# Edge sort of a two-layer graph attention kernel: running counts summed in PSUM, one-hots stored column-innermost, permutation and node tiles beside the look-ups

## The chip, the core and the metric

One Trainium2 chip, one core. A core has a matrix engine (PE, whose loads of stationary operands are shown as PEld), a vector engine (DVE), a scalar engine (ACT), a general engine (POOL) and SP, which only issues transfers; each has its own queue of instructions and works through it in order. Matrix products read SBUF and write PSUM, which has eight banks of 512 f32 values a partition. The metric is the device time of one execution in microseconds (us).

## The reference

3125 nodes of 256 features, 50000 edges (src, dst), sorted by dst, to which a loop of its own is added for the first 625 nodes only. Two layers of graph attention and, beside them, a token mixer and a mixture of experts:

```python
loops = jnp.arange(625)
src = jnp.concatenate([edge_index[0], loops])
dst = jnp.concatenate([edge_index[1], loops])
h = (x @ W).reshape(n, heads, ch)
e = leaky_relu((h * a_src).sum(-1)[src] + (h * a_dst).sum(-1)[dst], 0.2)
w = exp(e - segment_max(e, dst)[dst])
alpha = w / segment_sum(w, dst)[dst]
out = segment_sum(h[src] * alpha[:, :, None], dst)
...
xn = layernorm(x)
x = x + gnn(xn) + mix(xn)
x = x + ffn(layernorm(x))
```

The kernel doesn't rely on the given order of the edges. It sorts them itself by blocks of 128 destinations, so that both edge layers can gather the rows of one block after another. The change lies in this sort.

## The kernel before

`build` calls `sort_phase`, then an edge layer, the step between, a second edge layer with the mixer, and the experts. All of the change is in `sort_phase`. It is written out by hand, a program for each engine with semaphores between; the order of an engine's instructions is the order in the text.

The 50625 edges lie as 128 partitions x EC = 400 columns. A key dst is split in hi (which of NT = 25 blocks of 128 nodes) and lo (the node in the block). Columns go in chunks of CH = 20 and quads of QUAD = 4. The stages:

1. Counting (L381 to 390; PE L678 to 686; ACT L604 to 608). For each chunk DVE makes `on_hi` (which of 25 blocks, 500 elements) and `on_lo` (which of 128, 2560 elements, each column's 128 values side by side). For each of its 20 columns PE multiplies the two: 128 x 25 counts for each lo and hi, in `ps_cnt`. ACT copies them into `cnt`, with the columns innermost.
2. Sums (L392 to 414). DVE adds `cnt` up to totals, PE makes prefixes over the partitions (L688, 689), DVE turns them into the first slot of each block (`first`, `begin`, `blk`), and then scans each of the 25 blocks over 400 columns (`upto`, L405). ACT rounds `upto` to f16 (`coarse`), DVE subtracts it for the remainder (`fine`, in the memory of `cnt`, L414).
3. Look-ups (PE `pair` L697, `look_up` L712; ACT L636 to 643; DVE L416 to 428). The keys were written to memory and come back along the free dimension (`lo_b`), DVE turns them into one-hots with the keys on the partitions (`on_loT`, printed as on_lo, L420). PE's `pair(q)` makes for the four columns of a quad which edges of a column share a lo; ACT's relu (L641) makes `same` of it. `look_up(q)` then adds for each column three products of 25 columns in `ps_cnt`: keys by coarse, keys by fine, same by on_hi. DVE's `read_spot(n)` picks and adds (L425, L428), which gives the slot of each edge, `spot`. Beside it DVE does `nodes(n)` (weights, statistics of the node rows, roots), PE `weights(q)` and ACT `prepare(q)`, small products that fold the attention and mixer weights, at fixed quads.
4. Permutation (L499 to 513; PE L783 to 794). DVE splits all spots in lane and tile and makes for each of the 400 columns a stationary one-hot of 128 (`at_lane`, times the source node, L511) and a moving one of 420 (`at_tile`, L513), in a ring of 8. PE adds their product up in `ps_src`: the sorted list of sources. Between them, every 16 columns, PE takes one of 25 tiles of node rows: `turn_node(t)` (two transposes, L769) and `node_product(t)` (L778, two products of 328 columns in f32). ACT copies the transposes (`xnT`, L664), normalises a later tile (L646) and copies three outputs (L655 to 657). SP writes them to `table1`.
5. Marks: 50 more such pairs (L530, L532, PE L800) for the ends of the blocks, and a short tail up to the gathers of the first edge layer.

`spot` needs all counts, the placing needs spots, and the gathers need the whole list.

## Time and profile before

| | us |
|---|---|
| median of 3 runs | 2333.94 (2331.91 to 2334.95) |
| the profiled execution, its own time | 2338.52 |
| its span | 2336.8 |
| of the span: sort up to the first gather | 480 |
| PE, DVE, ACT, POOL busy over the span | 1636, 1440, 673, 990 |

The profile is of one execution. A timeline row gives the start in us from the span's start, the duration in us, engine, line, operation, output and inputs with shape, how many instructions it stands for, and in brackets the idle time of the engine ahead of it with what ended it. Names are those of the memory that is written, so `fine` appears as cnt, `on_loT` as on_lo, and `at_lane`, `at_tile` as upto. The ends of PE's products are modelled and neighbours overlap; its rate is read from the starts. DVE's and ACT's neighbours overlap by about 0.1 us too.

### The profile page before, as it was taken

What the parts mean: (1) busy time and instruction counts of PE and PEld (TensorE: products, weight loads), DVE (VectorE), ACT (ScalarE), POOL (GpSimd) and SP (SyncE); (2) the same over time, 40 slices, a digit from 0 to 9 for tenths busy, and PEclk for the clock granted to TensorE, in tenths of its full rate; (3) what the DMA queues carried; (4) which work ended last, traced back from release to release, by engine and by line L of the source; (5) the groups of instructions that cost most, each with busy time, mean ns of one, the idle gap of its engine ahead of it and who ended that gap; (6) DMA issues with size and microseconds to landing.
All of it is one profiled execution on the core that took longest, in us unless ns stands there. A gap on an engine that the chain in (4) does not pass through costs nothing. (4 is left out here: it accounts for less than half of the span.)

```text
span 2336.8 us, 30199 instructions
## 1 busy us (share of the span) xinstructions
PE 1636.0 (70%) x7854; PEld 1030.0 (44%) x7854; DVE 1439.7 (62%) x4226; ACT 673.4 (29%) x2135; POOL 990.0 (42%) x986
## 2 busy tenths in 40 slices
PE   1179788605777777674635888988987880699996
PEld 1068333203443444442422455655655550666654
DVE  8965999925777777777215556466555465532322
ACT  2246111004466456544310011112111110123332
POOL 0010000057777777740047777556555200045553
PEclk9999999856678667767655878888977975589998
DMA  2043001134444444440154545344434308223332
GB/s 73 0 141 109 26 30 42 35 116 122 124 123 125 141 123 125 141 60 3 38 175 135 172 131 142 102 118 131 124 95 120 47 2 277 59 46 59 53 56 30
DMA packets 116983, 220.46 MB, mean 94 GB/s; under 512 B 30830, under 2 KB 79580, under 8 KB 113628
## 3 DMA queue, kind: packets, MB, share of 16 engines
q0 software_dynamic: 51584, 125.44, 22.6%
q1 hardware_dynamic: 45814, 71.65, 9.2%
q10 hardware_dynamic: 19430, 21.51, 2.8%
q8 instruction: 72, 1.18, 0.2%
q14 instruction: 83, 0.68, 0.1%
HBM read 190.98 MB, written 28.47 MB: 94 GB/s over the span
## 5 line engine op out<-in xcount | busy, mean ns | idle before, releaser
L904 POOL DMA_INDIRECT rows_h<-table,src_col x840 | 832.7, 991 | 870.3 <-POOLq L123 509.8
L1192 PE MATMUL ps_o<-rows_h,to_dst 128*128 128x260 f32 (+1 forms) x1680 | 626.3, 495 | 153.8 <-DVE acc L1048 81.1
L1048 DVE TENSOR_TENSOR acc<-acc,ps_o 128x260 f32 (+1 forms) x840 | 355.2, 423 | 271.3 <-PE ps_o L1192 220.3
L1192 PEld LDWEIGHTS ps_o<-rows_h,to_dst 128*128 128x128 f32 x1680 | 345.1, 234 | 326.7 <-issue 189.2
L1098 ACT ACTIVATE rows_h<-rows_h 128x64 f32<-128x64 f32 x1260 | 301.7, 332 | 0.0
L1030 DVE TENSOR_SCALAR to_dst<-iota_row,dst_col,weight 128x128 f32<-128x128 f32 x420 | 142.9, 354 | 21.2 <-issue 14.8
L790 PE MATMUL ps_src<-upto 128*128 128x420 f16 x400 | 124.9, 343 | 38.1 <-DVE upto L513 5.1
L1811 POOL DMA_INDIRECT out<-y_out,into_i x56 | 88.2, 1575 | 110.7 <-DVE y_out L1952 93.9
L513 DVE TENSOR_SCALAR upto<-tile,order 128x420 f16<-128x420 f16 x400 | 129.9, 325 | 0.0
L1024 DVE TENSOR_SCALAR to_dst<-iota_row,dst_col 128x128 f32<-128x128 f32 x420 | 118.3, 294 | 18.3 <-issue 14.3
L511 DVE TENSOR_SCALAR upto<-iota,lo,src_mid 128x128 f16<-128x128 f16 x400 | 123.8, 310 | 0.0
L1803 POOL DMA_INDIRECT by_run<-routed_rows,from_i x56 | 55.2, 987 | 139.2 <-DVEq L1934 122.4
L1952 DVE TENSOR_SCALAR y_out<-y_sum,by_run 128x256 f32<-128x256 f32 x56 | 19.9, 354 | 144.7 <-DMA out<-y_out,into_i 96.5
L2056 PE MATMUL ps_xt<-ffn_w,xgT 128*128 x224 | 108.2, 606 | 0.7 <-ACT xgT L1984 0.7
L1451 ACT ACTIVATE mix_gT<-ps_up,mix_b_col 128x512 f32<-128x512 f32 (+1 forms) x56 | 36.0, 643 | 243.1 <-PE ps_up L1543 243.1
L1543 PE MATMUL ps_up<-mix_hnT,mix_w 128*128 128x512 f32 (+1 forms) x224 | 105.0, 594 | 0.0
L1554 PE MATMUL ps_dn<-mix_w,mix_gT 128*128 128x256 f32 x400 | 101.3, 396 | 0.0
L1992 ACT ACTIVATE hT<-ps_xt,ffn_b_col 128x128 f32<-128x128 f32 x224 | 64.2, 369 | 126.6 <-PE ps_xt L2066 126.5
L1124 PE MATMUL ps_ed<-ed,to_edge 128*128 x420 | 57.0, 188 | 55.9 <-issue 55.2
L790 PEld LDWEIGHTS ps_src<-upto 128*128 128x128 f16 x400 | 38.5, 96 | 123.0 <-DVE upto L511 101.0
L1554 PEld LDWEIGHTS ps_dn<-mix_w,mix_gT 128*128 128x128 f32 x400 | 78.4, 199 | 30.0 <-issue 20.6
L1124 PE MATMUL ps_run<-ed,to_edge 128*128 x420 | 49.4, 179 | 53.5 <-issue 52.7
(479 smaller groups left out, 2486.8 us busy)
## 6 DMA issues: line engine op xcount, KB each, us to landing
dst_b<-dst_row SPq DMA_DIRECT2D x24, 1120.0 KB, 6.5
rows_h<-table,src_col POOLq DMA_INDIRECT x840
cnt<-lo_row SPq DMA_DIRECT2D x20, 640.0 KB, 3.9
ffn_w<-in_L_ffn_W ACTq DMA_DIRECT2D x2, 4096.0 KB, 29.8
mix_xg<-xn_rows ACTq DMA_DIRECT2D x12, 514.0 KB, 4.2
table<-on_lo SPq DMA_DIRECT2D x25, 130.0 KB, 2.0
table<-tabrow SPq DMA_DIRECT2D x25, 129.0 KB, 2.3
xn_rows<-by_run SPq DMA_DIRECT2D x5, 642.5 KB, 4.6
```

The costliest lines, as they stand in the source:

```text
L511: dve.tensor_scalar(at_lane[:, y, :], iota16[:], lane[:, j:j + 1], src_mid[:, j:j + 1], ALU.is_equal, ALU.mult).then_inc(S["lane_set"], 1)
L513: dve.tensor_scalar(at_tile[:, y, :], tile16[:], tile_n[:, j:j + 1], None, ALU.is_equal).then_inc(S["tile_set"], 1)
L790: pe.matmul(ps_src[:, 0:TILES], at_lane[:, j % RING, :], at_tile[:, j % RING, :], start=j == 0, stop=j == EC - 1).then_inc(S["placed"], 1)
L904: pool.indirect_dma_start(rows[:, t % ROWS, :], None, table, bass.IndirectOffsetOnAxis(k["src_col"][:, t:t + 1], 0)).then_inc(gathered[t / ...
L1024: dve.tensor_scalar(to_dst[:, t % RING, :], iota_row[:], k["dst_col"][:, t:t + 1], None, ALU.is_equal).then_inc(S["to_dst_set"], 1)
L1030: dve.tensor_scalar(to_dst[:, t % RING, :], iota_row[:], k["dst_col"][:, t:t + 1], weight[:, c % 2, t % K, :], ALU.is_equal, ALU.mult).the ...
L1048: dve.tensor_tensor(at, at, ps_o[t % OUTS][:, 0:W], ALU.add).then_inc(S["added"], 1)
L1098: last_ = act.activation(msg, msg, ACT.Copy, scale=rows[:, z, C + h:C + h + 1])
L1124: last_ = pe.matmul(ps_ed[:, i * H * 3:(i + 1) * H * 3], to_edge[:, i * P:(i + 1) * P], ed3[:, bass.ds(blocks[j], 1)].rearrange("p o h w - ...
L1192: pe.matmul(ps_o[t % OUTS][:, 0:W], to_dst[:, t % RING, :], rows[:, t % ROWS, :], start=True, stop=True).then_inc(S["summed"], 1)
L1554: last = pe.matmul(dn[i // 2][:, i % 2 * C:(i % 2 + 1) * C], self.gT[:, f % 2, i * P:(i + 1) * P], self.w2[:, f, :], start=False, stop=f = ...
L2056: last = pe.matmul(ps_u[:, 0:ED], xgT[:, i % 2, c * P:(c + 1) * P], w1[:, bass.ds(e * CC + c, 1), :].rearrange("p o n -> p (o n)"), start= ...
```

## The change

- Counting: `on_lo` is laid out with the 20 columns of a chunk innermost; DVE compares against `number`, a table of 128 x 20 that POOL writes once, so that all operands run in steps of one. The stationary operand of a product now takes every 20th element. The product of the e-th column of a half chunk (HALF = 10 columns) covers the outputs of all later columns of that half too: 250, 225, ... 25 columns wide, with the same `on_hi` repeated. PSUM thus holds running counts within a half; ACT copies them as they lie, in f16, into `before`.
- Sums: DVE sums only the 40 halves (1000 elements) instead of scanning 400 columns: `in_half`, `until`, `carry_in`, split in `carry16` and `carry_fine`.
- Look-ups: four products a column instead of three: `carry16`, `carry_fine`, `before` of the preceding column (not for the first of a half), `same`.
- Permutation: it runs beside the look-ups. DVE's `place(n)` comes three chunks behind `read_spot`, makes the lanes of 20 columns with two operations on 2560 elements, and 20 tiles one by one; the ring of tiles has 28. Spots are split every three chunks. PE places 80 columns behind its look-ups, four after each quad.
- Nodes: from quad 46 on, every second quad, a transpose of a node tile, and in the quad between its product; the copies of ACT stand between its relus. `nodes`, `weights` and `prepare` come at earlier chunks and quads.
- The writes of tables, rows and weights go from SP's queue to POOL's. Buffers that shared memory now have their own.

```diff
-        on_lo = sb("on_lo", [P, 2, CH, P], F16)
-        cnt, upto = sb("cnt", [P, NT, EC]), sb("upto", [P, NT, EC + 1])
+        on_lo = sb("on_lo", [P, 2, P, CH], F16)
+        number = sb("number", [P, P, CH], F16)
+        before_flat = sb("before", [P, EC * NT], F16)
+        carry16, carry_fine = sb("carry16", [P, HALVES, NT], F16), sb("carry_fine", [P, HALVES, NT], F16)
-        RING = 8
+        RING, LANES, BEHIND = 28, 2, 3
...
-                    dve.tensor_tensor(on_lo[:, n % 2], iota16[:].unsqueeze(1).to_broadcast([P, CH, P]),
-                                      lo16[:, cols].unsqueeze(2).to_broadcast([P, CH, P]), ALU.is_equal).then_inc(S["lo_set"], 1)
+                    dve.tensor_tensor(on_lo[:, n % 2], number[:], lo16[:, cols].unsqueeze(1).to_broadcast([P, P, CH]),
+                                      ALU.is_equal).then_inc(S["lo_set"], 1)
...
-                link(dve.tensor_reduce(total[:], cnt[:], AX.X, ALU.add))
+                link(dve.tensor_copy(in_half, before[:].rearrange("p (a e) h -> p h a e", e=HALF)[:, :, :, HALF - 1]))
+                link(dve.tensor_tensor_scan(until.rearrange(flat), resets.rearrange(flat), in_half.rearrange(flat), 0.0, ALU.mult, ALU.add))
+                link(dve.tensor_copy(total[:], until[:, :, HALVES - 1]))
+                own.did(dve.tensor_tensor(carry_in, until, in_half, ALU.subtract))
...
-                for h in range(NT):
-                    dve.tensor_tensor_scan(upto[:, h, 1:EC + 1], ones_e, cnt[:, h, :], upto[:, h, 0:1],
-                                           ALU.mult, ALU.add).then_inc(S["upto_set"], 1)
...
-                    dve.tensor_tensor(fine[:, hs, :], upto[:, hs, :], coarse[:, hs, :], ALU.subtract).then_inc(S["fine_set"], 1)
+                link(dve.tensor_tensor(carry_in, carry_in, begin[:].unsqueeze(2).to_broadcast([P, NT, HALVES]), ALU.add))
+                link(dve.tensor_copy(carry16[:], by_half))
+                dve.tensor_tensor(carry_fine[:], by_half, carry16[:], ALU.subtract).then_inc(S["carry_in_set"], 1)
...
-                for j in range(EC):
...
-                    dve.tensor_scalar(at_lane[:, y, :], iota16[:], lane[:, j:j + 1], src_mid[:, j:j + 1],
-                                      ALU.is_equal, ALU.mult).then_inc(S["lane_set"], 1)
-                    dve.tensor_scalar(at_tile[:, y, :], tile16[:], tile_n[:, j:j + 1], None, ALU.is_equal).then_inc(S["tile_set"], 1)
+                def place(n):
+                    y, cols = n % LANES, slice(n * CH, (n + 1) * CH)
+                    if n >= LANES:
+                        dve.wait_ge(S["placed"], (n - LANES + 1) * CH)
+                    link(dve.tensor_tensor(at_lane[:, y], number[:], lane16[:, cols].unsqueeze(1).to_broadcast([P, P, CH]), ALU.is_equal))
+                    dve.tensor_tensor(at_lane[:, y], at_lane[:, y], src16[:, cols].unsqueeze(1).to_broadcast([P, P, CH]),
+                                      ALU.mult).then_inc(S["lane_set"], 1)
+                    for j in range(n * CH, (n + 1) * CH):
+                        if j >= RING:
+                            dve.wait_ge(S["placed"], j - RING + 1)
+                        dve.tensor_scalar(at_tile[:, j % RING, :], tile16[:], tile_n[:, j:j + 1], None, ALU.is_equal).then_inc(S["tile_set"], 1)
+                for n in range(CHUNKS):
+                    if n >= BEHIND:
+                        place(n - BEHIND)
+                    read_spot(n)
+                    if n + 2 < CHUNKS:
+                        turn_keys(n + 2)
+                    if n % BEHIND == BEHIND - 1 or n == CHUNKS - 1:
+                        spots(n // BEHIND * BEHIND, n + 1)
+                    nodes(n)
+                for n in range(CHUNKS - BEHIND, CHUNKS):
+                    place(n)
...
+                def node(q):
+                    if q == NODE0 - 2:
+                        act.wait_ge(S["norm_set"], 1)
+                        normed(0)
+                        normed(1)
+                    t, turn = divmod(q - NODE0, 2)
+                    if turn == 0 and 0 <= t < NT:
+                        act.wait_ge(S["turned"], t + 1)
+                        act.activation(xnT[:, t % 2].rearrange("p c n -> p (c n)"), ps_tot[:, 0:C], ACT.Copy).then_inc(S["xnT_set"], 1)
+                        if t + 2 < NT:
+                            normed(t + 2)
+                    if turn == 0 and 1 <= t <= NT:
+                        outputs(t - 1)
...
-                        last_ = pe.matmul(ps_cnt[n % 2][:, e * NT:(e + 1) * NT], on_lo[:, n % 2, e, :], on_hi[:, n * CH + e, :],
-                                          start=True, stop=True)
+                        at = e % HALF
+                        later = HALF - at
+                        last_ = pe.matmul(ps_cnt[n % 2][:, e * NT:(e + later) * NT].rearrange("p (x h) -> p x h", h=NT), on_lo[:, n % 2, :, e],
+                                          on_hi[:, n * CH + e, :].unsqueeze(1).to_broadcast([P, later, NT]), start=at == 0, stop=at == HALF - 1)
...
-                        pe.matmul(at, keys(c), coarse[:, :, c], start=True, stop=False)
-                        pe.matmul(at, keys(c), fine[:, :, c], start=False, stop=False)
+                        pe.matmul(at, keys(c), carry16[:, c // HALF, :], start=True, stop=False)
+                        pe.matmul(at, keys(c), carry_fine[:, c // HALF, :], start=False, stop=False)
+                        if c % HALF:
+                            pe.matmul(at, keys(c), before[:, c - 1, :], start=False, stop=False)
                         last_ = pe.matmul(at, same[:, q % PAIRS, e, :], on_hi[:, c, :], start=False, stop=True)
...
+                late = (BEHIND + 1) * CH
                 for q in range(EC // QUAD):
                     if q + 1 < EC // QUAD:
                         pair(q + 1)
                     look_up(q)
                     weights(q)
+                    node(q)
+                    for j in range(q * QUAD - late, (q + 1) * QUAD - late):
+                        if j >= 0:
+                            place(j)
```

How the instructions stand on the engines is plainest at the nodes. PE, before, in the permutation: the placing products in runs (L790), with a node's transposes (L769) and its product (L778, the name ps_n is ps_cnt):

```order
L721 MATMUL ps_n<-cnt,on_lo 128x25
L722 MATMUL ps_n<-on_hi,same 128x25
L790 MATMUL ps_src<-upto 128x420 x9
L769 MATMUL ps_lo<-ident,by_run 128x128 x2
L790 MATMUL ps_src<-upto 128x420 x6
L778 MATMUL ps_n<-gat_w,on_lo 128x328 x2
```

The last look-up stands ahead of all placing, and sixteen placing products come with each node.

PE, of the change, at quad 46 and the start of quad 47 (L723 and L727 are the pairing, L740 to 744 the look-up of one column, L784 the transposes, L814 the placing):

```order
L740 MATMUL ps_n<-carry_1,on_lo 128x25
L741 MATMUL ps_n<-carry_fine,on_lo 128x25
L743 MATMUL ps_n<-before,on_lo 128x25
L744 MATMUL ps_n<-on_hi,same 128x25
L784 MATMUL ps_tot<-ident,by_run 128x128 x2
L814 MATMUL ps_src<-at_tile,at_lane 128x420 x4
L723 MATMUL ps_lo<-not_after,ident_1 128x512
L727 MATMUL ps_lo<-on_lo 128x128 x4
L740 MATMUL ps_n<-carry_1,on_lo 128x25
```

The transposes, four placing products and a pairing now stand ahead of the look-up of quad 47. ACT, before, after all look-ups, for one node:

```order
L664 ACTIVATE on_lo<-ps_lo 128x256
L646 ACTIVATE by_run<-by_run,nbias,rstd 128x256
L655 ACTIVATE on_lo<-ps_n 128x260
L656 ACTIVATE ed_0<-ps_n 128x4
L657 ACTIVATE on_hi<-ps_n 128x64
```

Nothing of the look-ups stands between these.

ACT, of the change, for two quads with a node (L683 is the relu of the look-ups):

```order
L683 ACTIVATE same<-ps_lo 128x512
L673 ACTIVATE xnT<-ps_tot 128x256
L652 ACTIVATE by_run<-by_run,nbias,rstd 128x256
L661 ACTIVATE tabrow<-ps_small 128x260
L662 ACTIVATE ed_0<-ps_small 128x4
L663 ACTIVATE qk<-ps_small 128x64
L683 ACTIVATE same<-ps_same 128x512
```

The five operations of a node stand between the relu of one quad and that of the next. DVE, of the change, one chunk while the node rows' statistics last (L511, L512 and L517 are `place`, L428 and L431 `read_spot`, L423 `turn_keys`):

```order
L511 TENSOR_TENSOR at_lane<-number,lo_1 128x2560
L512 TENSOR_TENSOR at_lane<-at_lane,src_1 128x2560
L517 TENSOR_SCALAR at_tile<-tile_1,order 128x420 x20
L428 TENSOR_TENSOR picked<-ps_n,on_hi 128x500
L431 TENSOR_REDUCE spot<-picked 128x20
L423 TENSOR_SCALAR on_lo<-lo_b,iota_col 128x2560
L450 BN_STATS halves<-by_run 128x6 x5
```

The placing of a chunk stands ahead of the reading of a later one on DVE.

## Rows read from the trace of the kernel before

**Rows 1.** Stretches: length, then busy PE, PEld, DVE, ACT, POOL (instructions), PEclk, DMA.
```profile
11.73:78.32 66.59, 13.14 (x380) 11.73 (x380) 66.59 (x40) 19.40 (x20) 0.00 (x0) 1.00 0.12 36
78.32:128.28 49.96, 1.75 (x24) 1.55 (x24) 46.50 (x40) 10.39 (x6) 0.00 (x0) 1.00 0.16 40
128.28:236.21 107.93, 100.63 (x1722) 85.28 (x1722) 59.38 (x110) 63.15 (x112) 10.51 (x20) 1.00 0.34 117
236.21:423.40 187.19, 150.99 (x546) 60.48 (x547) 187.02 (x807) 35.49 (x122) 0.00 (x0) 0.98 0.10 32
423.40:449.42 26.02, 21.05 (x56) 5.59 (x55) 25.63 (x115) 0.57 (x3) 0.00 (x0) 0.80 0.18 62
```
**Rows 2.** Timeline in the counting, one chunk and the next (start, duration).
```profile
15.06 0.67 DVE L385 TENSOR_TENSOR on_hi<-iota,hi 128x500 f16<-128x500 f16 x1
...
15.29 0.69 PE L684 MATMUL ps_n<-on_hi,on_lo 128*128 128x25 f16 x20 [4.02 <-DVE on_lo L387]
...
15.65 2.82 DVE L387 TENSOR_TENSOR on_lo<-iota,lo 128x2560 f16<-128x2560 f16 x1
...
18.38 0.67 DVE L385 TENSOR_TENSOR on_hi<-iota,hi 128x500 f16<-128x500 f16 x1
```
**Rows 3.** Timeline of DVE, two operations with one source.
```profile
169.31 0.88 DVE L420 TENSOR_SCALAR on_lo<-cnt,iota_col 128x2560 f16<-128x2560 f16 x1
...
464.74 0.95 DVE L574 TENSOR_SCALAR by_run<-by_run 35x1536 f32<-35x1536 f32 x1
```
**Rows 4.** Timeline of PE, first look-up product, and one column in the middle.
```profile
129.33 0.59 PE L703 MATMUL ps_lo<-not_after,ident 128*128 128x512 f16 x1 [37.41 <-DVE on_lo L420]
...
155.51 0.21 PE L720 MATMUL ps_n<-coarse,on_lo 128*128 128x25 f16 x1
155.54 0.23 PE L721 MATMUL ps_n<-cnt,on_lo 128*128 128x25 f16 x1
155.59 0.20 PE L722 MATMUL ps_n<-on_hi,same 128*128 128x25 f16 x1
155.63 0.38 PE L703 MATMUL ps_same<-not_after,ident 128*128 128x512 f16 x1
```
**Rows 5.** Instructions on the tile mark (duration in ns min/median/max).
```profile
L805 PEld LDWEIGHTS ps_n<-ident,mark x4: 267/289/289, 450.1 to 450.6; 128*105 128x105 f32 x4
```
**Rows 6.** Timeline of DVE in the sums.
```profile
80.19 10.57 DVE L393 TENSOR_REDUCE total<-cnt 128x25 f32<-128x10000 f32 x1 [1.87 <-ACT cnt L606]
...
93.50 23.66 DVE L405 TENSOR_TENSOR_SCAN upto<-ones_t,upto,cnt 128x400 f32<-128x400 f32 x25
...
117.37 10.87 DVE L414 TENSOR_TENSOR cnt<-upto,coarse 128x2005 f16<-128x2005 f32 x5
```
**Rows 7.** Timeline of DVE in the look-ups, from one chunk's reading to the small work.
```profile
168.00 0.68 DVE L425 TENSOR_TENSOR upto<-ps_n,on_hi 128x500 f32<-128x500 f32 x1 [1.75 <-PEq L727]
...
170.10 1.07 DVE L446 BATCH_NORM_STATS2 halves<-by_run 128x6 f32<-128x256 f32 x3
```
**Rows 8.** Timeline of PE and ACT in the permutation, a node's product and transposes.
```profile
290.37 1.32 PE L778 MATMUL ps_n<-gat_w,on_lo 128*128 128x328 f32 x4
...
291.52 3.62 PE L790 MATMUL ps_src<-upto 128*128 128x420 f16 x10
...
294.99 0.38 PE L769 MATMUL ps_same<-ident,by_run 128*128 128x128 f32 x2
...
295.27 2.65 PE L790 MATMUL ps_src<-upto 128*128 128x420 f16 x6
...
295.40 0.38 ACT L664 ACTIVATE on_lo<-ps_same 128x256 f32<-128x256 f32 x1 [3.11 <-PE ps_same L769]
...
295.68 0.59 ACT L646 ACTIVATE by_run<-by_run,nbias,rstd 128x256 f32<-128x256 f32 x1
...
299.08 0.39 ACT L655 ACTIVATE on_lo<-ps_n 128x260 f32<-128x260 f32 x1 [2.81 <-PE ps_n L778]
299.37 0.17 ACT L656 ACTIVATE ed<-ps_n 128x4 f32<-128x4 f32 x1
```
**Rows 9.** The gathers' group on the page (busy, mean ns of one, idle before).
```profile
L904 POOL DMA_INDIRECT rows_h<-table,src_col x840 | 832.7, 991 | 870.3 <-POOLq L123 509.8
```

300 lines of the change are left out of this document (142 added, 158 removed).

## The prediction

> **What bounds the kernel now.** I cut the sort, the first 449 us of the span, into its stages by DVE's timeline, read the busy time of every engine in each stretch, then the rows of the costly operations, and last the order of what waits for what at the seams. The stages [rows 1]: counting 66.6 us, sums 50.0, look-ups 107.9, permutation 187.2, marks 26.0; the rest (0 to 11.7 us, and everything from 449.4 us on) is untouched in kind. In each stage one engine is busy almost throughout: DVE in counting, sums and permutation (66.59 of 66.59, 46.50 of 49.96, 187.02 of 187.19), PE in the look-ups (100.6 of 107.9). So the sort is a row of stages, each bound by one engine while the others wait, and the next stage starts when the last column of the one before is through. Nothing of a later stage hides what is saved here, since the gathers need the sorted list. All stages after the sort keep their length.
>
> **Counting (DVE).** A chunk of 20 columns costs on_hi 0.67 and on_lo 2.82 us, one chunk each 3.32 us [rows 2]. on_hi stays. on_lo is the same 2560 elements in another order, so that every operand runs in steps of one element. Now L387 passes 2560 elements in 2.82 us, which is 0.15 us and one element a tick of 1.04 ns; one of its operands (lo) stands still along the innermost dimension. Operations with one source, in steps of one, go at two elements a tick in f32 (L574, 1536 in 0.95 us) and four in f16 (L420, 2560 in 0.88) [rows 3]: half the width, twice the rate. The same doubling for a two-source op gives 2560/1.92 + 0.15 = 1.48 us; bounds 0.88 and 2.82. I take 1.48, as the operation still has two sources and can't be the 0.88. A chunk is then 3.32 - 1.34 = 1.98 us, 20 of them 39.6 instead of 66.4.
> The Trainium skill ("VectorE: DVE Perf Modes", the perf-mode tier table) gives 16-bit `tensor_tensor` twice its base rate and no more, in SBUF; no row of before has such an operation in steps of one.
> PE's part grows: ten products of 250, 225, ... 25 columns twice a chunk, 2750 columns instead of 500. Warm (2.4 GHz) that is 1.15 us a chunk, cold (1.2 GHz) 2.3 us. The 512-column product L703 lasts 0.59 us cold and 0.38 warm [rows 4], which shows that PE starts cold after a pause. Cold it would bind (2.3 over 1.98). Products run back to back at the start, so I expect warmth after two or three chunks and add 1 us; all cold adds 7. The stationary load now steps 40 bytes a column: the loads of before (20 products in 0.69 us, less the 0.2 that one lasts, over 19: a spacing of 0.027 us [rows 2]) may not hold their speed. Nearest rows: products whose moving operand steps by 802 bytes (L720, L721) are followed after up to 0.05 us where a dense one allows 0.03 [rows 4], so about 2 times: 0.06 us a load. Upper end: L805, an f32 load in steps of 16 bytes, 0.289 us for 105 columns, 0.35 for 128 [rows 5]. At 0.06 the chunk is 1.5 us warm, under 1.98: hidden by DVE. ACT's copy (no longer transposed) is hidden as before.
>
> **Sums (DVE).** Gone: the reduction 10.57, 25 scans 23.66, the remainder 10.87 us [rows 6], with the wait between for ACT. In their place, on 1000 elements each: copy, scan, subtraction (beside PE's prefix), addition, cast, subtraction. At one element a tick 1.15 us each; the scan by L405, 23.66/10000 elements, 2.4 us. The seven small steps and PE's prefix between 90.76 and 93.50 stay, 2.7 us. Sum: 2.4 + 4 x 1.15 + 2.7 + 0.4 for the small new ones = 10.1 us. The last chunk's wait stays 1.9 (PE longer, ACT shorter). Look-ups begin at 11.7 + 39.6 + 1 + 1.9 + 10.1 = 64.2 us, not 128.3. **Gain 64.** The key loads (lo_b) no longer wait for the scans, and are there.
>
> **Look-ups, permutation, nodes: now one stage.** Before: 107.93 + 187.19 = 295.1 us.
> PE, per quad of four columns: pair 0.44, look-up 0.48 (0.12 a column of three products [rows 4]). The change adds a fourth product to nine columns in ten, but its moving operands are dense now: 4 x 0.027 = 0.11 a column, at worst 4 x 0.04 = 0.16. I take 0.45 a quad; the worst adds 0.2. Placing: 420 columns warm 0.18 us, four a quad 0.72, loads hidden under them.
> DVE, per chunk: place, two operations of 1.48 in sequence (spacing 2.9), 20 tiles of 0.235 (half of 187.19/400 [rows 1], 4.7) = 7.7 with the wait between; read and turn 168.00 to 170.10 = 2.1 [rows 7]; 9.8 in all. Six instructions of 0.2 every third chunk: 1.2. The small work (statistics, weights, roots) is 59.4 - 20 x 2.1 = 17.4 us [rows 1], 5 of it in chunks 0 to 2, the other 12.4 in chunks 3 to 8.
> Course: the first chunk is found 8.3 us after the start as now (PE cold), two more at 4.9 (PE-bound: (107.93 - 8.3)/20): 64.2 + 18.1 = 82.3. Rest of DVE's chunk 2: 5. Chunks 3 to 8 are DVE-bound: 6 x 9.8 + 2 x 1.2 + 12.4 = 73.6, until 161. PE has 8.5 us a chunk there and is hidden.
> Then nodes, every second quad from 46. **Here I expect a new wait.** ACT, in order, waits for PE's transposes of node t, then does xnT, norm, three outputs, and only then the relu that PE's next look-up needs. From the rows of before [rows 8]: ACT starts 0.13 us after PE is free (295.40 to 295.27); xnT holds it 0.28 (until norm starts), norm 0.50 (0.59 less the 0.1 that neighbours overlap), the outputs 0.29 and about 0.2, relu 0.60: 2.0 us. PE has 0.72 of placing and 0.44 of pairing to do meanwhile, and waits 0.85. Two quads: 2.0 + look-up 0.45 + product 1.15 (290.37 to 291.52) + placing 0.72 + pair 0.44 + look-up 0.45 + transposes 0.28 = 5.5 us. DVE's 9.8 a chunk is less than 2.5 x 5.5 = 13.7 and is hidden. First node free at 161 + 4.5 (two norms, relu, two quads); 24 periods 132; from the last node to the last look-up 9.6: 307. Then DVE alone: read and six instructions 2.5, and three chunks of placing 23.1: 332.7. It was 423.4.
> Queues: the table writes go from SP to POOL, behind nothing but memsets and sixteen small loads of long before. POOL takes about 1 us to issue 128 rows (L904 [rows 9]), a table a period of 5.5 us; the five xn writes have five times the rows, some 5 us each, and a table buffer is awaited only two nodes later: hidden, no gain, a few us at worst. SP's key loads were never late for it. The weights' products move earlier in the look-ups, about 4 us of PE, under DVE now.
>
> **Sum** against the profiled execution, 2338.5 us (2336.8 span): 423.4 - 332.7 = 90.7 less, 2248; the median of the runs is 4.6 lower: 2333.9 - 90 = **2244**, I say 2245. Of the 90, 64 are before the look-ups and 27 in the merged stage.
>
> **Rivals.**
> A. *on_lo and the lanes stay at one element a tick* (2.82 us; only DVE's 16-bit f16 rows with one source are seen fast). Counting +27, chunks 3 to 8 +16, the last three +8, the node part hidden: 2245 + 51 = 2296. Against it: the doubling of one-source rows. Chance 0.08.
> B. *ACT's relu isn't late* (the products are fast enough to overlap otherwise): PE alone, 4.6 a pair of quads: 24 x 0.9 less, 2223. Against it: ACT's order in the program. 0.06.
> C. *Strided loads cost all 128 columns singly at the moving operand's 1.8 ns*, 0.23 us: counting 4.6 a chunk, +53; placing 0.23 over 0.18, +10: 2308. 0.05.
> D. **Slower**: *they cost what L805 shows, 0.35 us*, on PE. Counting 7.0 us a chunk instead of 1.98, +100; nodes 8 x 0.17 x 25 = +34, and 4 more at the end: 2383. It outweighs the gain from 0.28 us a load: 400 L - 39.6 + 200 (L - 0.18) = 90. For it: PE alone carries both uses, and L805 is the only stepped stationary in the trace. Against: it is f32. 0.04.
> The Trainium skill ("SBUF — State Buffer", section "Door 1", its note on 16-byte lines) speaks against this change: an access that leaves its line pays, 16-bit data being free up to 8 elements, and here the step is 20. By that rule, with the whole penalty on the load, the time would be C's or D's. The stepped moving operands of the look-ups [rows 4] agree that there is a penalty, about 0.02 us in 25 columns.
>
> **How the numbers follow.** My forecast 0.77, with a range of its own of 2222 to 2268 (node period 5.2 to 6.0, cold counting +7, look-ups +0.2 a quad, strided sums +3). With B and A within reach the range is 2212 to 2300, which leaves out C, D and some tail of the forecast: 0.18. Faster by over 0.2% (4.7 us, about what runs of this kernel can tell apart): A, B, C and the forecast but for 0.02 that something unforeseen eats it: 0.93; within 0.02; slower 0.05.
>
> **What would show it.** Counting: on_lo at 1.5 us, chunks 2.0 apart, PE's products not back to back. Sums: look-ups start near 64 us. Merged stage: DVE never waits in chunks 3 to 8; from node 0 on ACT's relu ends last before PE's first look-up product, one node each 5.5 us; then 23 us of DVE alone. Wrong if stepped loads space products over 0.1 us, if on_lo lasts 2.8, if PE's clock falls to half in the merged stage, or if POOL's writes hold the table buffers (ACT waiting on DMA).

## The result, and the profile after

The changed kernel takes 2252.4 us (median of 4 runs, 2249.3 to 2253.1) against 2334.0 beside it: a ratio of 0.965, 95% interval 0.963 to 0.967. Forecast were 2245 and 0.962, so the gain is 82 us where 90 were promised. In the profiled executions the first gather, which needs the sorted list, starts at 399.51 us instead of 481.02: the sort gives 81.5 us, the whole difference of the medians. The two spans differ by 85.9; the other 4.4 us lie behind the sort, where nothing was changed, and belong to single executions (two profiles of the changed kernel differ by 3.1 us there).

The same view as [rows 1], cut at the new seams: counting, sums with the wait ahead of them, chunks 0 to 2, chunks 3 to 8, the node part, the last spots and placings, the marks.
```profile
core 0: us, PE busy (x) PEld busy (x) DVE busy (x) ACT busy (x) POOL busy (x), PEclk, DMA share, GB/s
11.91:53.14 41.23, 33.72 (x380) 32.35 (x380) 40.48 (x40) 10.86 (x20) 7.29 (x14) 1.00 0.36 111
53.14:67.47 14.33, 2.76 (x24) 2.57 (x24) 11.23 (x15) 1.06 (x2) 0.00 (x0) 0.70 0.00 0
67.47:91.30 23.83, 21.68 (x430) 17.33 (x431) 14.05 (x32) 14.07 (x26) 0.00 (x0) 0.89 0.39 138
91.30:166.54 75.24, 47.27 (x633) 36.15 (x630) 72.08 (x197) 16.30 (x30) 2.18 (x3) 0.81 0.15 52
166.54:316.10 149.56, 126.99 (x1489) 95.69 (x1490) 109.52 (x290) 60.55 (x180) 26.08 (x31) 0.98 0.24 84
316.10:341.82 25.72, 20.12 (x83) 12.25 (x83) 25.38 (x75) 0.00 (x0) 0.00 (x0) 0.87 0.03 12
341.82:367.85 26.03, 20.23 (x53) 5.15 (x52) 25.63 (x116) 0.00 (x0) 0.00 (x0) 0.80 0.00 1
```
Counting went from 66.6 to 41.2 us, the sums from 50.0 to 14.3, and look-ups and permutation, 295.1 us one after the other, are one stage of 274.3 (67.47 to 341.82). DVE is busy in 72.1 of 75.2 us of chunks 3 to 8, PE in 127.0 of 149.6 of the node part. The marks are as they were. Of the three savings only that of the counting is taken out by a run (experiments 1 and 2); the 35.6 us of the sums and the 20.8 of the merged stage are differences of these stretches, and no run puts the writes back on SP's queue.

Counting, DVE's timeline (start, duration), against [rows 2]:
```profile
12.51 1.48 DVE L390 TENSOR_TENSOR on_lo<-number,lo 128x2560 f16<-128x2560 f16 x1
13.91 0.67 DVE L388 TENSOR_TENSOR on_hi<-iota,hi 128x500 f16<-128x500 f16 x1
14.49 1.49 DVE L390 TENSOR_TENSOR on_lo<-number,lo 128x2560 f16<-128x2560 f16 x1
16.73 0.68 DVE L388 TENSOR_TENSOR on_hi<-iota,hi 128x500 f16<-128x500 f16 x1 [0.75 <-PE ps_n L704]
```
And PE's:
```profile
14.13 4.63 PE L704 MATMUL ps_n<-on_hi,on_lo 128*128 128x250 f16 x40 [2.69 <-DVE on_lo L390]
19.15 1.71 PE L704 MATMUL ps_n<-on_hi,on_lo 128*128 128x250 f16 x20 [0.39 <-issue]
21.37 1.70 PE L704 MATMUL ps_n<-on_hi,on_lo 128*128 128x250 f16 x20 [0.51 <-issue]
```
on_lo lasts 1.48 us and, from the fifth chunk on, chunks are 1.99 apart, as forecast. The slow start costs one stall of 0.75 us: the first two chunks of products take 4.63 us together, 2.3 each, which is 2750 columns at 1.2 GHz; the later ones take 1.70 each, of the 1.99 that DVE gives them. (The PEclk column reads 1.00 all through the counting, so the level is read here from the durations. From 68 to 72 us, after PE had stood for 7.2 us, the column does read 0.50, and the first product of the look-ups lasts 0.58 us as in [rows 4].)

The sums, DVE's timeline, against [rows 6]:
```profile
55.61 2.04 DVE L398 CAST at_tile<-before 128x1000 f32<-128x1000 f16 x1 [2.47 <-ACT before L625]
57.68 2.24 DVE L400 TENSOR_TENSOR_SCAN at_tile<-at_tile 128x1000 f32<-128x1000 f32 x1
...
63.03 1.19 DVE L414 TENSOR_TENSOR at_tile<-at_tile,begin 128x1000 f32<-128x1000 f32 x1
64.26 1.10 DVE L416 CAST carry<-at_tile 128x1000 f16<-128x1000 f32 x1
65.40 2.04 DVE L417 TENSOR_TENSOR carry_fine<-at_tile,carry 128x1000 f16<-128x1000 f32 x1
67.47 0.89 DVE L423 TENSOR_SCALAR on_lo<-lo_b,iota_col 128x2560 f16<-128x2560 f16 x1
```
The 45 us of reductions and scans are 9.8 us of operations on 1000 elements (the sixth, L403, 1.20 too). Two of the six, L398 and L417, take 2.04 us where 1.15 were expected.

The node part, one period. ACT's timeline:
```profile
211.02 0.39 ACT L673 ACTIVATE xnT<-ps_tot 128x256 f32<-128x256 f32 x1 [3.60 <-PE ps_tot L784]
211.30 0.59 ACT L652 ACTIVATE by_run<-by_run,nbias,rstd 128x256 f32<-128x256 f32 x1
...
212.22 0.62 ACT L683 ACTIVATE same<-ps_same 128x512 f16<-128x512 f32 x1
212.69 0.63 ACT L683 ACTIVATE same<-ps_lo 128x512 f16<-128x512 f32 x1
216.48 0.38 ACT L673 ACTIVATE xnT<-ps_tot 128x256 f32<-128x256 f32 x1 [3.16 <-PE ps_tot L784]
```
PE's, in the same stretch:
```profile
211.75 0.39 PE L727 MATMUL ps_lo<-on_lo 128*128 128x128 f16 x4
212.89 0.19 PE L740 MATMUL ps_n<-carry,on_lo 128*128 128x25 f16 x1 [0.75 <-ACT same L683]
```
And what PE, DVE and ACT waited for from 160 to 330 us (us in total, times, longest):
```profile
PE ps_n L740 <- ACT same L683: 29.6, 26, 11.8
PE ps_src L814 <- DVE at_tile L517: 4.4, 2, 2.9
```
```profile
DVE picked L428 <- PEq L749: 33.5, 11, 4.1
```
```profile
ACT xnT L673 <- PE ps_tot L784: 83.9, 25, 3.7
ACT by_run L652 <- DVEq L473: 14.0, 1, 14.0
```
This is the new wait of the forecast: ACT goes from xnT through norm and outputs to the relu (L683), PE stands for 0.75 us before its look-up (L740) in every period, and ACT itself idles 3.2 to 3.7 us in nearly every period for PE's transposes. DVE waits about 3 us a chunk: it is hidden. One of PE's waits is of another kind, 11.8 us: ACT stood 14.0 us for the roots of the norm, which DVE reaches only at the end of chunk 8, while PE had work that needed no norm.

### The profile page after: what moved, and what is told of

Same layout as the page of the kernel before. It is cut to its first block and busy times, and to the rows that moved or that the text cites. A ratio compares the mean times of both kernels' runs of the same rounds, so it can differ in the third digit from the quotient of the medians.

```text
span 2250.9 us, 30173 instructions
## 1 busy us (share of the span) xinstructions
PE 1614.0 (72%) x8214; PEld 1061.9 (47%) x8214; DVE 1358.4 (60%) x3877; ACT 647.2 (29%) x2130; POOL 1023.4 (45%) x1023
## 3 DMA queue, kind: packets, MB, share of 16 engines
q0 software_dynamic: 53952, 133.20, 24.5%
## 5 line engine op out<-in xcount | busy, mean ns | idle before, releaser
L1225 PE MATMUL ps_o<-rows_h,to_dst 128*128 128x260 f32 (+1 forms) x1680 | 617.9, 488 | 157.6 <-DVE acc L1081 89.3
L1225 PEld LDWEIGHTS ps_o<-rows_h,to_dst 128*128 128x128 f32 x1680 | 339.4, 231 | 330.7 <-issue 193.0
L814 PE MATMUL ps_src<-at_tile,at_lane 128*128 128x420 f16 x400 | 94.2, 367 | 9.6 <-DVE at_tile L517 8.7
L517 DVE TENSOR_SCALAR at_tile<-tile,order 128x420 f16<-128x420 f16 x400 | 97.9, 325 | 5.0 <-PE ps_src L814 5.0
L350 POOL DMA_DIRECT2D table<-tabrow x25 | 21.2, 848 | 157.7 <-ACT tabrow L661 157.7
L1157 PEld LDWEIGHTS ps_ed<-ed,to_edge 128*128 128x128 bf16 x420 | 43.1, 103 | 89.8 <-issue 81.2
```

Of the source, the lines that this page charges most:

```text
L517: dve.tensor_scalar(at_tile[:, j % RING, :], tile16[:], tile_n[:, j:j + 1], None, ALU.is_equal).then_inc(S["tile_set"], 1)
L814: pe.matmul(ps_src[:, 0:TILES], at_lane[:, n % LANES, :, j % CH], at_tile[:, j % RING, :], start=j == 0, stop=j == EC - 1).then_inc(S["pla ...
L1157: last_ = pe.matmul(ps_ed[:, i * H * 3:(i + 1) * H * 3], to_edge[:, i * P:(i + 1) * P], ed3[:, bass.ds(blocks[j], 1)].rearrange("p o h w - ...
L1225: pe.matmul(ps_o[t % OUTS][:, 0:W], to_dst[:, t % RING, :], rows[:, t % ROWS, :], start=True, stop=True).then_inc(S["summed"], 1)
```

## Experiments

The first gather's start is the end of the sort as seen from outside: 481.02 before, 399.51 after (400.28 in a second profile of the same kernel). Differences are taken there, and in the ratios to the kernel before, which itself took 2334.0, 2329.3, 2327.7 and 2331.3 us in the four groups of runs.

**0. The changed kernel again**, as the measure for experiments 6 to 8.

> The changed kernel as it is, beside the next three on the same chip, as the measure for them. Its ratio to the kernel before should be 0.965 again; nothing else is asked of it.

Measured: 2247.0 us, ratio 0.964 [0.962, 0.966].

**1. The new layout of on_lo alone, in the kernel before.**
```
- on_lo = sb("on_lo", [P, 2, CH, P], F16)
+ on_lo, number = sb("on_lo", [P, 2, P, CH], F16), sb("number", [P, P, CH], F16)
- tensor_tensor(on_lo[:, n % 2], iota16[:].unsqueeze(1)..., lo16[:, cols].unsqueeze(2)..., ALU.is_equal)
+ tensor_tensor(on_lo[:, n % 2], number[:], lo16[:, cols].unsqueeze(1)..., ALU.is_equal)
- pe.matmul(..., on_lo[:, n % 2, e, :], on_hi[:, n * CH + e, :], ...)
+ pe.matmul(..., on_lo[:, n % 2, :, e], on_hi[:, n * CH + e, :], ...)
```


> One part of the change alone: the kernel before, with only the one-hots of the counting (on_lo) in the new layout, built against the table number, and read by PE in steps of 40 bytes. Everything else (the sums on DVE, the look-ups, the separate permutation) is as before. Theory: DVE's 2.82 us become 1.48, a chunk 1.98, the stage 26 to 27 us shorter, nothing comes back later, since the sums wait for the last chunk as before: 2334 - 26 = 2308 us. PE's 20 products of 25 columns show loads of about 150 ns and still fit in 1.98 us. Rival (the stepped load is slow enough to space the products, 0.1 us or more each): a chunk takes over 2.0 us, PE is what DVE waits for, and the gain is under 20 us.

Measured: 2299.1 us, ratio 0.987 [0.985, 0.989]; the first gather at 454.25, 26.8 us earlier. PE's timeline in the counting:
```profile
19.98 1.37 PE L688 MATMUL ps_n<-on_hi,on_lo 128*128 128x25 f16 x20 [0.61 <-issue]
```
and the group of its weight loads, up to 60 us:
```profile
L688 PEld LDWEIGHTS ps_n<-on_hi,on_lo 128*128 128x128 f16 x400 | 26.1, 165 | 16.0 <-issue 16.0
```
The very same 20 products took 0.69 us in [rows 2]; only the step of the stationary operand differs. (1.37 - 0.2)/19 = 0.062 us a product against 0.027: a stepped f16 load costs 0.035 us more, and it is hidden. The forecast took 0.06, and the change would have lost only from 0.28 on (rival D). So the layout is worth its 27 us by itself; by the ratio it is 30 us, 25 to 34.

**2. on_lo back in the old layout, the rest as changed.** The same lines the other way round.

> One part of the change undone: the changed kernel, but the one-hots of the low keys (on_lo) are laid out as in the kernel before (a key's 128 columns together), compared against iota16 with lo16 stepping from key to key, and PE loads them without a step. Theory (the layout of the operands sets DVE's speed, 1.48 us against 2.82): a chunk of the counting takes 2.82 + 0.50 = 3.32 us instead of 1.99, 20 x 1.33 = 26.6 us more, little of it given back, so 2252 + 27 = 2279 us. PE's loads there fall from 154 ns to about 100, and that brings nothing, as PE waits for DVE. Rival (the counting would be PE's to set, 1.70 us of products a chunk now, and the stepped loads had cost part of what DVE gained): the products of a chunk get clearly shorter than 1.70, and the loss is smaller than 27.

Measured: 2271.8 us, ratio 0.975 [0.973, 0.976]; first gather at 426.80, 27.3 later.
```profile
L390 DVE TENSOR_TENSOR on_lo<-iota,lo 128x2560 f16<-128x2560 f16 x20 | 56.4, 2822 | 0.0
```
```profile
26.12 2.46 PE L704 MATMUL ps_n<-on_hi,on_lo 128*128 128x250 f16 x20 [0.86 <-issue]
```
Both directions give the same 27 us at the first gather (by the ratios 30 and 23 us, each with some 5 of uncertainty), so nothing of this part's worth depends on the others. The running counts fit under DVE in both layouts, but not at the same clock. Here PE stands for 0.86 us in nearly every chunk of 3.32, and its 20 products take 2.46 us in all of them: 2750 columns at 1.2 GHz are 2.29. In the changed kernel, where PE stands for 0.29 us in a chunk of 1.99, they take 1.70. At the lower level they would not fit under 1.99, so the cover of the counting rests on the higher one. One expectation failed: the dense loads of this run take 137 ns on average where about 100 were expected, against 154 for the stepped ones of the changed kernel. The two runs differ in clock too, so the step's price is read from the 25-column products of experiment 1.

**3. ACT's order in the node part.**
```
+ def rest_of_node(q):            # normed(t + 2), outputs(t - 1)
  for q in range(EC // QUAD):
      ...relu of quad q...
+     rest_of_node(q - 1)
      prepare(q)
-     node(q)                     # xnT, normed(t + 2), outputs(t - 1)
+     node(q)                     # xnT alone
```


> The changed kernel with ACT's order of work in the node part altered: after the copy xnT ACT takes the relu of the next quad of look-ups at once, and the norm of the node tile after next and the three copies of a finished one come behind it. No work is added or left out. Theory (PE's wait of 0.75 us before every second quad's look-ups, 31.4 us in 28 waits, is ACT's order alone, since ACT stands idle for 3.2 us a period right after): those waits go, a node period falls from 5.47 to about 4.7 us, 24 x 0.75 = 18 us, so 2252 - 18 = 2234 us; PE stays the bound (DVE needs 9.8 us a chunk, PE 2.5 x 4.7 = 11.8). Rival (the wait only moves: the norm or the copies are then late for PE's transposes or its next node product, or DVE's one-hots become the bound): the period stays above 5.2 and under 6 us are gained.

Measured: 2225.8 us, ratio 0.955 [0.953, 0.956], 1% under the changed kernel's 0.965; first gather at 377.22, 22.3 us earlier. PE's waits from 160 to 310 us:
```profile
PE ps_n L744 <- ACT same L686: 11.8, 1, 11.8
```
The 25 short waits are gone and the one long one stays. The 24 periods between the first xnT and the last (171.50 to 285.02) are 4.73 us each, where they were 5.62 (171.95 to 306.85). That is 0.89 a period, though the waits named in the profile make up 0.71 (17.8 us over 25). The rest is no second cause: a wait is counted from the modelled end of the last product, while the next one could have started before that end. From start to start, PE's pairing and the look-up behind it lie 1.14 us apart in the changed kernel (211.75 and 212.89 above) and 0.22 here:
```profile
209.79 0.39 PE L731 MATMUL ps_lo<-on_lo 128*128 128x128 f16 x4
210.01 0.18 PE L744 MATMUL ps_n<-carry,on_lo 128*128 128x25 f16 x1
```
So the wait cost 0.92 us in such a period, and ACT's order accounts for all of it.

**4. Two of the moving operands stepped.**
```
- carry16, carry_fine = sb("carry16", [P, HALVES, NT], F16), sb("carry_fine", [P, HALVES, NT], F16)
+ apart = sb("apart", [P, NT, 2 * HALVES], F16)   # both tables, head by head
+ carry16, carry_fine = (apart[:, :, x * HALVES:(x + 1) * HALVES].rearrange("p h a -> p a h") for x in range(2))
```


> The changed kernel with the two carry tables stored head by head (128 x 25 x 80 numbers of 16 bits), so that the moving operand of two of the four look-up products of each column steps by 160 bytes from value to value, as coarse and fine did before (802 bytes there); before and on_hi stay without a step. DVE writes the tables in the same order, without a step. Theory (a product of 25 columns with a dense moving operand takes 0.025 us, and 0.12 us for three took so long before since two of them were stepped): a column of four products takes 0.10 now and about 0.14 to 0.15 then, 20 x 0.045 = 0.9 us a chunk, PE is the bound from chunk 8 or 9 on, so 10 to 11 chunks x 0.9 = 9 to 10 us more, less 2 us for DVE's two writes of the tables (2.04 us each now): 2252 + 8 = 2260 us. Rival (the time of a small product does not hang on the moving operand's step, and the price of the before kernel was another one's, as of its clock): no difference in a column, and 2 us less, 2250 us.

Measured: 2257.9 us, ratio 0.969 [0.967, 0.971]; first gather at 414.25, 14.7 us later. A column of PE's look-ups:
```profile
214.00 0.21 PE L741 MATMUL ps_n<-apart,on_lo 128*128 128x25 f16 x1
214.03 0.23 PE L742 MATMUL ps_n<-apart,on_lo 128*128 128x25 f16 x1
214.08 0.20 PE L744 MATMUL ps_n<-before,on_lo 128*128 128x25 f16 x1
214.13 0.17 PE L745 MATMUL ps_n<-on_hi,same 128*128 128x25 f16 x1
```
The changed kernel has 0.025 us from each product to the next, 0.10 a column; here two of the four spacings are 0.05, and a column takes 0.15. With 8 columns in a node period that is 0.4 us, and the period is 6.02 us instead of 5.62: 9.6 over 24. The theory holds, and its total was low (8 us), because the chunks before the nodes pay too (xnT of node 0 at 176.13 against 171.95). DVE's two writes of the tables, dense now, are 1.20 us each instead of 1.10 and 2.04. By the ratio the kernel loses 9 us, give or take 5.

**5. A fifth product in every column.**
```
+ pe.matmul(at, keys(c), nothing[:], start=False, stop=False)   # 25 zeros
  last_ = pe.matmul(at, same[:, q % PAIRS, e, :], on_hi[:, c, :], start=False, stop=True)
```


> The changed kernel with one more product in every column of the look-ups, of the same one-hots with 25 zeros: the numbers stay the same. Theory (a small product with a dense moving operand costs 0.025 us, and PE sets the time in the first three chunks and from chunk 8 on): 20 x 0.025 = 0.5 us a chunk, 14 chunks, 7 us more, so the price that the change pays for the third sort of count (the product with the table before) is 18 x 0.025 = 0.45 us a chunk or 6 us in all. Rival (PE is bound by its queue's turns and the waits between quads, not by the products): under 2 us.

Measured: 2255.3 us, ratio 0.967 [0.966, 0.969]; first gather at 407.18, 7.7 us later; the 24 periods take 139.6 us instead of 134.9, 0.2 more each, which is 8 x 0.025. Where PE is the bound every small product counts, so the fourth product that the change adds costs an estimated 6 us of its gain (18 a chunk, 14 chunks, 0.025 us each).

**6. at_lane of the permutation in the old layout.**
```
- tensor_tensor(at_lane[:, y], number[:], lane16[:, cols].unsqueeze(1)..., ALU.is_equal)
+ tensor_tensor(at_lane[:, y], iota16[:].unsqueeze(1)..., lane16[:, cols].unsqueeze(2)..., ALU.is_equal)
```
and so for the multiplication by src16 and PE's reading, at_lane[:, n % LANES, j % CH, :].

> A second part of the layout undone: the changed kernel with the lane one-hots of the permutation (at_lane) laid out key by key again, compared against iota16 and multiplied with src16 in that shape, and loaded by PE without a step. Theory (DVE is the bound only in chunks 3 to 8 and in the last three placings, and each of its two operations goes from 1.49 to 2.82 us): 2 x 1.33 = 2.7 us for each of 9 placings, 24 us, while in the node part DVE's 12.5 us a chunk still lie under PE's 14.1: 24 us over the changed kernel, and its sort ends at 366. The placings on PE (0.18 us each) stay as they are without the stepped load, since 420 columns stream for longer than either load. Rival 1 (the stepped load of the placing does cost PE time, 0.02 us or more each): the node part gets shorter by 0.4 us a chunk or more, 4 us. Rival 2 (DVE has no such slack in the node part, as its 3 to 4 us of waits a chunk are a matter of turns): all 20 placings cost, 53 us.

Measured: 2271.7 us, ratio 0.976 [0.975, 0.978], beside 0.964 [0.962, 0.966] for the changed kernel on the same chip; first gather at 424.00, 23.7 to 24.5 later. Both operations take 2.82 us. The starts of DVE's reading in the node part stay 14.1 us apart, and its waits there shrink:
```profile
208.20 0.68 DVE L428 TENSOR_TENSOR picked<-ps_n,on_hi 128x500 f32<-128x500 f32 x1 [1.39 <-PEq L749]
222.39 0.68 DVE L428 TENSOR_TENSOR picked<-ps_n,on_hi 128x500 f32<-128x500 f32 x1 [1.26 <-PEq L749]
236.48 0.68 DVE L428 TENSOR_TENSOR picked<-ps_n,on_hi 128x500 f32<-128x500 f32 x1 [0.28 <-PEq L749]
```
PE's loads in the placings fall from 147 to 99 ns, and four placings last 0.88 us as before: the stepped load lies under the 420 columns. Added up, experiments 2 and 6 are rival A's 51 us, as it was priced; no run has both.

**7. The node work earlier and thinner, with ACT's order of 3.**
```
- NODE0 = 46                      # a node every 2 quads
+ NODE0, EVERY = 24, 3
+ statistics(range(15))           # DVE, while it waits for chunk 0; the other 10 and the variance in chunk 0
- if n == 6: roots()       if n == 8: second_roots()
+ if n == 1: roots()       if n == 2: second_roots()
```
The weights' work moves to quads 3, 9 and 15 on PE, to 1 to 18 on ACT, and PE waits for the two weights that gat_w needs, not for four.

> The changed kernel with ACT's order of work from act_order and the node work earlier and thinner: DVE takes the statistics while it waits for the first look-ups (15 node tiles before chunk 0 is found, 10 after), the roots at chunks 1 and 2, PE's and ACT's work on the weights moves to quads 1 to 18, and the node tiles start at quad 24, one every three quads instead of one every two from quad 46. Nothing is left out. Theory (PE's look-up work is the bound only because its node work begins after it has idled through chunks 3 to 8; spread over all of them, PE needs 5 x 1.6 + 1.7 x 1.45 = 10.4 us a chunk and DVE 7.7 + 2.1 + 0.4 = 10.2): chunks 3 to 19 take 17 x 10.4 = 177 us from 91, the last spot is read at about 268 and the last placing ends at 293, where the changed kernel stands at 341.8 and act_order at 319.5: about 26 us under act_order, 2200 us. Rival (two engines at their bound wait for each other, as the tables of two chunks are all the slack between them): a chunk takes 11.5 us or more, and the gain on act_order is under 10 us.

Measured: 2200.8 us, ratio 0.946 [0.944, 0.947], 46 us under the changed kernel beside it (2247.0); the first gather, at 354.02, comes 23 us earlier than in experiment 3. DVE reads the last spots at 270.69, forecast 268. The stretch from chunk 3's reading to the last, in the columns of [rows 1]:
```profile
105.24:270.69 165.45, 160.57 (x2056) 125.37 (x2053) 163.35 (x434) 75.80 (x200) 35.39 (x29) 1.00 0.26 89
```
PE 160.6 and DVE 163.4 of 165.5 us. DVE waits for nothing in this stretch and PE for 3.8 us in all: both engines are nearly full, and turns cost next to nothing. This version beats both kernels.

**8. The same, with the placings two chunks behind instead of three** (BEHIND = 2).

> As early3, but the placings run two chunks behind the look-ups instead of three, and the spots are worked out for two chunks at a time. Theory (the three placings after the last look-up are 23 us of DVE alone, 7.7 each): one of them goes inside, 7.7 us less, while the small operations on spots come once in two chunks instead of three, 1.2 us x 0.17 a chunk = 0.2, 3.4 us more on DVE in all: 4 us under early3. Rival (the chunk that goes inside takes as long there, since DVE is the bound at every chunk): the total of DVE's work is the same, nothing is gained, and the small operations make it 3 us slower than early3.

Measured: 2201.5 us, ratio 0.946 [0.944, 0.948]; first gather at 354.86. My theory fell and the rival stands. The last spots are read at 279.16, 8.5 us later than in 7, and then two placings follow instead of three: DVE's sum of work is the same. (The rival's 3 us more for the small operations came out as 0.8.) Where an engine is full throughout, moving its work from the tail to the middle brings nothing.

**9. Experiment 7 with ACT's old order.**
```
- rest_of_node(q - 1)                       # behind the next relu
+ node(q): xnT and normed(t + 2) in the first quad of three, outputs(t) in the third
```


> As early3, but ACT takes its node work where it falls due again: the norm right behind the copy xnT, and the three copies of a finished tile in the third quad of its period, all ahead of the next quad's relu. Theory (PE and DVE are close to even in early3, so what PE waits for the relu comes out in full): the relu is late by about 0.35 us in one quad of three behind the norm and hardly behind the copies, 1.7 x 0.35 = 0.6 us a chunk over 15 chunks: 9 us over early3. Rival (with PE ahead of DVE by a chunk the wait is covered): within 2 us of early3, and ACT's order was worth something only where PE was the bound alone.

Measured: 2213.2 us, ratio 0.950 [0.948, 0.951]; first gather at 363.86, 9.8 us later than in 7. PE's waits from 90 to 290 us:
```profile
PE ps_n L740 <- ACT same L683: 7.2, 23, 0.4
```
and DVE's in the same stretch, where experiment 7 has 2.9 us in one wait:
```profile
DVE picked L428 <- PEq L749: 12.3, 7, 3.5
```
With both engines nearly full PE's small waits come out in full, and by somewhat more than their sum, as in experiment 3; they had no cover.

**10. The value of a placing in the tile one-hots instead of in at_lane.**
```
- tensor_tensor(at_lane[:, y], at_lane[:, y], src16[:, cols]..., ALU.mult)
- tensor_scalar(at_tile[...], tile16[:], tile_n[:, j:j + 1], None, ALU.is_equal)
+ tensor_scalar(at_tile[...], tile16[:], tile_n[:, j:j + 1], src_mid[:, j:j + 1], ALU.is_equal, ALU.mult)
```


> As early3, but the number that a placing writes (the source node) is multiplied into the tile one-hots, as a second operation of the same DVE instruction (is_equal, then mult by a column of 32 bits), and at_lane is a plain one-hot: the 1.49 us of its multiplication go from every placing. In the kernel before an instruction with both operations took 310 ns for 128 columns, one with the comparison alone 325 ns for 420. Theory 1 (the time is that of the columns at the rate of the comparison alone, as both operations pass in one go): 325 ns stay, DVE needs 8.3 us a chunk, PE with about 9.8 becomes the bound, and what is gained is mostly the three last placings, 4.5 us, 2196 us. Theory 2 (the second scalar takes the instruction to one element a tick, which is what 310 ns for 128 columns would say: 0.1 more than the rate of the comparison gives): 420 columns take 0.3 us longer each or so, 20 x 0.3 - 1.5 = 4.5 us more a placing, 20 x 4.5 = 90 us slower than early3.

Measured: 2202.3 us, ratio 0.945 [0.943, 0.947], no difference from 7 that can be told; first gather at 352.27. Its group of DVE:
```profile
L515 DVE TENSOR_SCALAR at_tile<-tile,order,src_mid 128x420 f16<-128x420 f16 x400 | 123.0, 389 | 0.0
```
Neither theory holds: the second operation adds 0.063 us to 420 columns (389 against 326 ns), not nothing and not 0.3. Twenty of them follow each other 0.08 us later, 1.6 us, against the 1.49 taken away.

## Why the prediction was right, and where it was off

**What bounds, and the order of stages: right.** One engine bound each stage before, and the saving in the counting came out at the end without loss. The 26.8 and 27.3 us of experiments 1 and 2 are the forecast's 20 x 1.34.

**on_lo, 1.48 us: right.** The halved width doubles the rate for two sources too, once every operand runs in steps of one (L390 1.48, old layout 2.82). The Trainium skill ("VectorE: DVE Perf Modes", the perf-mode tier table) allows 16-bit `tensor_tensor` two times its base rate and no more; the rows agree.

**PE in the counting: right in kind, and the cover was thin.** The stepped load was put at 0.06 us, and the 25-column products of experiment 1 follow each other after 0.062. Products of 25 to 250 columns took 1.70 us a chunk where 1.5 were forecast, under 1.99. At 1.2 GHz they take 2.3 to 2.46 (experiment 2), as the forecast had it, and would bind; that the higher level would come and stay in the counting was expected without a row that showed it, and experiment 2 shows that it need not: here luck had a part. Rivals C and D are out: they would have shown chunks of 4.6 and 7.0 us. The rule on 16-byte lines that spoke for them (the Trainium skill, "SBUF — State Buffer", section "Door 1") holds in kind for the loads, as a step of 40 bytes makes one of 128 columns 165 ns instead of 104 in experiment 1 and 147 instead of 99 in the placings of experiment 6. At that size it decided nothing here.

**The sums: the term was mis-sized by 1.8 us.** "4 x 1.15" took one element a tick for all; L398 and L417 took 2.04 us each, and the step of their operands is the cause as far as experiment 4 shows it: L417 alone falls from 2.04 to 1.20 when everything is dense. L398 was not tried. The last chunk's wait was 2.47 us and not 1.9, PE's 1.70 us instead of 0.69 behind the last on_lo being longer than allowed for. With the counting begun 0.2 us later and 0.6 longer than 40.6, the look-ups began at 67.5 instead of 64.2.

**Chunks 0 to 8: 99.1 us against 96.7.** Chunk 1 took 6.5 us and not 4.9, as the weights' products (1.3 us of PE, L756 and L759), which were said to lie "under DVE", and a wait of 0.5 for ACT's relu stand in it, and DVE waits for that chunk:
```profile
75.08 0.68 DVE L428 TENSOR_TENSOR picked<-ps_n,on_hi 128x500 f32<-128x500 f32 x1 [5.93 <-PEq L749]
...
81.61 0.68 DVE L428 TENSOR_TENSOR picked<-ps_n,on_hi 128x500 f32<-128x500 f32 x1 [2.71 <-PEq L749]
...
86.30 0.68 DVE L428 TENSOR_TENSOR picked<-ps_n,on_hi 128x500 f32<-128x500 f32 x1 [0.86 <-PEq L749]
```
"DVE never waits in chunks 3 to 8" was wrong by one wait of 1.82 us, for chunk 4 at 112.65. Before it PE stood for 11.4 us at quad 20, where the weights' part of the look-ups waits for u_b, which DVE adds only behind the statistics of chunk 3:
```profile
102.72 0.41 DVE L482 TENSOR_TENSOR u_b<-ps_mark,bx_b 128x256 f32<-128x256 f32 x1
```
```profile
103.23 0.66 PE L766 MATMUL ps_small<-ident,u_b 128*128 128x128 f32 x2 [11.39 <-issue]
```
The profile calls that wait "issue", since the semaphore's sender isn't recorded; the code (the wait for u_set ahead of L766) and the 0.1 us between the two rows name it. The forecast moved the weights' products and left out what they wait for. PE's 8.5 us of work in a chunk of 12 took up most of it. One of the forecast's signs of being wrong did show: PEclk reads 0.50 from 94 to 106 us and from 160 to 171, after PE had stood for 11.4 and 11.8 us, and four placings at 105.29 last 1.61 us against 0.92 at 107.59. It stayed small, since most of it lies where DVE is the bound, and the node part as a whole reads 0.98.

**The node period: the mechanism right, its size 5.62 for 5.5.** A period inside a chunk is 5.46 us (211.02 to 216.48), with the relu last and PE waiting 0.75 by the profile, 0.92 from start to start, for the forecast's 0.85. But two in five have a chunk's end in them and are 5.9 us, PE waiting there for its own last product before it reports the chunk. Over 24 periods that makes 134.9 us for 132. The first node came 0.9 later than forecast. The forecast never asked why the node work starts where it does: PE stands 11.8 us before node 0 and 11.4 us at quad 20, in a stretch that DVE bounds. With the second gone, 3.5 us left of the first, and the nodes spread over all chunks, experiment 7 gives 23 us more than experiment 3. It changes several of these at once, and which of them gives how much is not shown.

**Rival B** had the place and the price right: it is what ACT's order costs (experiment 3, 22.3 us; B gave 22). As a forecast of this kernel it was wrong, since the order is what it is.

**The tail: right.** The stretch from 316.10 to 341.82, 25.7 us, is the 25.6 of the forecast, DVE busy throughout.

**The queues: nothing, as forecast.** POOL issued 25 table writes at 0.85 us each and the five xn writes at 0.87, not 5: five times the rows cost no more to issue. That term was wrong, and nothing hung on it.
```profile
L350 POOL DMA_DIRECT2D table<-tabrow x25 | 21.2, 848 | 157.7 <-ACT tabrow L661 157.7
L352 POOL DMA_DIRECT2D xn_rows<-by_run x5 | 4.4, 872 | 0.0
```
Nearly all misses of size went the same way: 3.3 us up to the look-ups, 2.4 in chunks 0 to 8, 3.8 in the nodes; with the last look-ups 0.4 shorter that is the 9 us between 332.7 and 341.8.

## What to carry to other kernels

When two bounded stages are merged, add up each engine's work over the merged stretch: in experiment 7 PE and DVE have 161 and 163 us of it and take 165 from the reading of chunk 3 to that of chunk 19, where the changed kernel takes 217 for 174 and 174, since its node work starts late and each engine stands for the other in turn. In an in-order engine that serves a full one, put what the full one needs next ahead of what must only be done sometime (a wait of 0.75 us in a period of 5.5 was worth 1% of the kernel). A layout that makes the producer fast may make the consumer's loads slower, so price it on the smallest product that the consumer runs, and at the lower clock too: the counting's products fit under DVE's 1.99 us only at the higher one.

## What the runs showed of the hardware that I had not expected

- A stepped stationary operand (f16, 40 bytes from column to column) costs a load 50 to 60 ns (165 against 104 in experiment 1, 147 against 99 in experiment 6), and a run of 25-column products 0.035 us each. Nothing shows beside 420 columns.
- Twenty products of 25 to 250 columns took 2.46 us in each of 20 chunks where PE stood 0.86 us between chunks (experiment 2), and 1.70 from the third chunk on where it stood 0.29. The first is the duration of 1.2 GHz (2750 columns in 2.29 us); the second is shorter than 1.2 GHz allows. The PEclk column read 1.00 in both. The layout of the loads differs too, and no run separates it from the pauses.
- A stepped moving operand costs less: two of them in a column of four products of 25 columns add 0.05 us to it (steps of 160 bytes, 0.15 against 0.10), and steps of 802 bytes cost no more (0.12 for three products with two stepped, [rows 4]).
- On DVE some operations with a stepped operand take twice as long and others don't: L398 (f16 read in steps of 500 bytes) and L417 (two sources, one f32 in steps of 160 bytes) take 2.04 us for 1000 elements, while L416, one source, the same f32 in steps of 160 bytes, takes 1.10. What tells them apart stays open.
- A second scalar operation in a DVE instruction costs 0.063 us over 420 f16 columns.
- Two engines that hand chunks to each other through a pair of buffers can both be nearly full, 97 and 99% busy over 165 us.
